# Router scores in a dense mixture stage: two products where there were three

### What does this kernel compute?

```python
scores = xf @ gate_w.T                                  # 8 experts
ew, ei = jax.lax.top_k(scores, 2)
ew = jax.nn.softmax(ew, axis=-1)
x1 = jax.nn.silu(jnp.einsum('td,ehd->teh', xf, w_gate))
x3 = jnp.einsum('td,ehd->teh', xf, w_up)
expert_out = jnp.einsum('teh,edh->ted', x1 * x3, w_down)
onehot = jax.nn.one_hot(ei, N_EXPERTS, dtype=ew.dtype)
comb = jnp.einsum('ta,tae->te', ew, onehot)
routed = jnp.einsum('te,ted->td', comb, expert_out)
shared = jax.nn.silu(xf @ sh_gate.T) * (xf @ sh_up.T) @ sh_down.T
sgate = jax.nn.sigmoid(xf @ se_gate_w.T)
return routed + sgate * shared
```

### What does the change do?

The two parts of the router weights are put side by side in one tile, `w_r[:, c, 0, :]` the high and `w_r[:, c, 1, :]` the low one. For each of 4 row tiles and 2 chunks of the contraction, the high rows are multiplied with both parts in one product of 20 columns, and the low rows with the high part in one of 10 columns, added onto the first 10. The two halves of 10 columns stay apart in PSUM, and VectorE adds them with a reduction where it had copied.

```diff
-        w_r, w_r_raw = pair("w_r", [P, KC, NR]), sb("w_r_raw", [P, KC, NR])
+        w_r, w_r_raw = sb("w_r", [P, KC, 2, NR], F32R), sb("w_r_raw", [P, KC, NR])
...
                 for i in range(TPB):
+                    at, rows = i * 2 * NR, slice(i * P, (i + 1) * P)
                     for c in range(KC):
-                        last = exact(ps_t[:, i * NR:(i + 1) * NR], lambda m: y_t[m][:, b % 2, c, i * P:(i + 1) * P],
-                                     lambda m: w_r[m][:, c, :], c == 0, c == KC - 1)
+                        nc.tensor.matmul(ps_t[:, at:at + 2 * NR], y_t[0][:, b % 2, c, rows],
+                                         w_r[:, c, :, :].rearrange("p k e -> p (k e)"), start=(c == 0), stop=False,
+                                         skip_group_check=True)
+                        last = nc.tensor.matmul(ps_t[:, at:at + NR], y_t[1][:, b % 2, c, rows], w_r[:, c, 0, :], start=False,
+                                                stop=(c == KC - 1), skip_group_check=True)
                 last.then_inc(t_full, 1)
...
                 dve.wait_ge(t_full, b * 4 + 3)
-                nc.vector.tensor_copy(scores[:, :, :], ps_t[:, 0:TPB * NR].rearrange("p (i e) -> p i e", e=NR)[:, :, 0:NE])\
-                    .then_inc(t_free, 1)
+                halves = ps_t[:, 0:TPB * 2 * NR].rearrange("p (i k e) -> p i e k", k=2, e=NR)[:, :, 0:NE, :]
+                nc.vector.tensor_reduce(scores[:, :, :], halves, AX_X, ALU.add).then_inc(t_free, 1)
...
-                nc.vector.tensor_copy(w_r[0][:, :, :], w_r_raw[:, :, :]).then_inc(r_ready, 1)
+                nc.vector.tensor_copy(w_r[:, :, 0, :], w_r_raw[:, :, :]).then_inc(r_ready, 1)
                 dve.wait_ge(r_ready, 1)
-                nc.vector.tensor_tensor(w_r[1][:, :, :], w_r_raw[:, :, :], w_r[0][:, :, :].bitcast(F32),
+                nc.vector.tensor_tensor(w_r[:, :, 1, :], w_r_raw[:, :, :], w_r[:, :, 0, :].bitcast(F32),
                                         ALU.subtract).then_inc(r_ready, 1)
```

### What did one profiled run look like?

How to read it: one execution, slowest core, us unless ns; L and a number is a source line. 1 busy time by engine, 2 the same in 40 slices (tenths; PEclk the granted TensorE clock), 3 DMA queues, 4 the chain that set the end, 5 groups by cost and what they waited for, 6 DMA issues and landing times. The chain is left out here.

```text
span 1038.3 us, 17900 instructions
## 1 busy us (share of the span) xinstructions
PE 957.4 (92%) x6076; PEld 766.7 (74%) x6076; DVE 605.2 (58%) x1972; ACT 495.7 (48%) x897; POOL 434.4 (42%) x410
## 2 busy tenths in 40 slices
PE   7899999997789999999992989999999789999997
PEld 5566766675589999999992656676767478888886
DVE  6677787877524444444444687786676235454535
ACT  7356556665104443433347265656666444333332
POOL 4453444425623223322336544554253544524233
PEclk9899999998889999999996899999999979999999
DMA  5443222201232333233104752624321010202111
GB/s 191 146 162 129 70 72 92 72 22 36 81 132 80 121 131 123 100 131 131 66 20 134 240 185 87 209 77 144 121 62 31 1 52 1 93 22 92 60 54 41
DMA packets 51968, 98.95 MB, mean 95 GB/s; under 512 B 7579, under 2 KB 23835, under 8 KB 51766
## 3 DMA queue, kind: packets, MB, share of 16 engines
q1 hardware_dynamic: 48822, 89.62, 25.5%
q0 software_dynamic: 3072, 8.39, 2.5%
HBM read 61.63 MB, written 36.36 MB: 94 GB/s over the span
## 5 line engine op out<-in xcount | busy, mean ns | idle before, releaser
L864 ACT ACTIVATE a_probs<-a_ps_b 128x512 f32<-128x512 f32 x320 | 187.7, 603 | 112.3 <-PE a_ps_b L936 109.8
L1181 DVE CUSTOM_DVE_ANT_0 a_masked_s<-a_ps_a,a_mask_f 128x512 f32<-128x512 f32 (+1 forms) x256 | 153.4, 620 | 83.2 <-PE a_ps_a L920 78.9
L920 PE MATMUL a_ps_a<-a_k_st,a_q_st 128*128 128x256 f32 (+3 forms) x512 | 191.6, 421 | 10.5 <-DVE a_nmax L1181 6.0
L529 POOL TENSOR_SCALAR_AFFINE_SELECT a_probs<-a_probs 128x512 f32<-128x512 f32 x128 | 80.5, 644 | 160.7 <-ACT a_probs L864 160.6
L920 PEld LDWEIGHTS a_ps_a<-a_k_st,a_q_st 128*128 128x128 f32 x512 | 95.9, 198 | 59.2 <-DVE a_nmax L1181 31.1
L936 PE MATMUL a_ps_b<-a_q_less,a_k_st 128*128 128x384 f32 (+3 forms) x512 | 134.0, 325 | 3.9 <-ACT a_probs L864 3.1
L1927 PE MATMUL exp_ps_o<-w_both,exp_h_hi 128*128 128x512 f32 x320 | 115.5, 402 | 0.0
L936 PEld LDWEIGHTS a_ps_b<-a_q_less,a_k_st 128*128 128x128 f32 x512 | 89.2, 192 | 29.4 <-ACT a_probs L864 18.3
L1845 ACT ACTIVATE exp_h_hi<-exp_ps_u 128x320 fp32r<-128x320 f32 x128 | 54.3, 438 | 87.2 <-PE exp_ps_u L1910 87.2
L2075 POOL TENSOR_TENSOR dense_h_lo<-dense_mixed,dense_h_hi 128x512 fp32r<-128x512 f32 x40 | 53.1, 1328 | 101.7 <-ACT dense_h_hi L2140 101.7
L1884 DVE SCALAR_TENSOR_TENSOR exp_h_lo<-exp_ps_u,exp_h_hi 128x320 fp32r<-128x320 f32 x128 | 61.4, 490 | 56.3 <-ACT exp_h_hi L1845 55.4
(11 more groups left out here) (290 smaller groups left out, 2127.4 us busy)
## 6 DMA issues: line engine op xcount, KB each, us to landing
w_raw<-in_m_w SPq DMA_DIRECT2D x16, 1024.0 KB, 5.6
scratch<-a_hi SPq DMA_DIRECT2D x24, 512.0 KB, 3.0
dense_mix_rows<-mix_rows SPq DMA_DIRECT2D x9, 768.0 KB, 6.3
scratch<-a_lo SPq DMA_DIRECT2D x24, 256.0 KB, 3.2
a_q_st<-scratch SPq DMA_DIRECT2D x64, 96.0 KB, 2.2
a_k_st<-scratch SPq DMA_DIRECT2D x64, 96.0 KB, 2.4
exp_rows<-dispatched SPq DMA_DIRECT2D x9, 640.0 KB, 3.9
dispatched<-kept_sub SPq DMA_DIRECT2D x9, 512.0 KB, 2.9
```

The costliest lines, as they stand in the source:

```text
L529: nc.gpsimd.affine_select(out=blocks, in_=blocks, compare_op=ALU.is_ge, fill=0.0, base=0, pattern=[[0, HPG], [1, P]], channel_multiplier=- ...
L864: nc.scalar.activation(probs[:, k, :], ps_b[k % B_BANKS][:, :], ACT.Exp, scale=scale).then_inc(exps, 1)
L920: last = nc.tensor.matmul(ps[:, at:at + wd], q_st[t % STACKS][:, h // PER_TILE, i * P:wd], k_st[t % STACKS][:, h, 0:wd], start=True, stop= ...
L1181: nc.vector.tensor_tensor_reduce(masked_s[n % 2][:, 0:wd], ps[:, 0:wd], mask_f[:, SEQ - wd:SEQ], -1.0, -NEG, ALU.add, ALU.min, nmax[:, t % ...
```

### What were the times without the change?

| what | value |
|---|---|
| time, median of 3 runs | 1039.01 us (1037.42 to 1040.25) |
| span of the profiled execution | 1038.3 us |
| its own time outside the profiler | not listed; the runs above stand beside it |
| TensorE busy (products) | 957.4 us, 92% of the span |
| TensorE weight loads busy | 766.7 us, 74% |
| VectorE busy | 605.2 us, 58% |
| ScalarE busy | 495.7 us, 48% |
| GpSimd busy | 434.4 us, 42% |

### What was expected?

The prediction took TensorE to bound the kernel where the change acts, busy for all 15.00 us from 860 to 875 us. Its sum was 1039.0 - 3.4 (products) - 0.5 (clock) = 1035.1 us, range 1032.3 to 1037.8 us.

### Faster or slower?

Change in run time: -0.75%.

The changed kernel takes 1030.51 us (median of 7 runs, 1028.74 to 1036.18) against 1039.01 us for the kernel before on the same chip (7 runs, 1037.32 to 1040.66). The ratio is 0.9925, with a 95% interval of 0.9906 to 0.9944.

The account below looks back on a forecast made before the run.

Parts of the forecast that it names:

- The products: In each batch's scores: 8 of 24 load-and-product pairs go at 0.1075 us, 20 columns costing what 10 do; four scores save 3.4 us.
- The clock: Behind the scores: a shorter score may spare a clock fall of about 1 us or only move it; counted as 0.5 us.
- The reduction: On VectorE: the 195 ns copy becomes a reduction about 0.1 us longer, off the path since TensorE uses scores some blocks later.
- the strongest way to the other side: Clock falls after all four scores: two more of 2.5 us each, plus a reduction delaying VectorE, leave about 1040.5 us.
- one spared fall: Behind the last score: six gate products took 2.46 us against 1.50 after the second; a shorter score may spare about 1 us.

### Why was the prediction right in its direction and wrong in its size?

**The main cause.** The gain comes mostly from the scores having 16 instead of 24 products of few columns in a row. With only that changed, and every tile in its old place, the kernel took 1032.38 us against 1038.29: 5.9 us less by the medians and 5.3 by the ratio (3.4 to 7.2), where the whole change gave 8.5 and 7.8. 3.6 us of it are the products themselves; the rest is TensorE's clock, which no longer falls behind the scores. A smaller part of the whole gain comes from tiles that moved by 32 bytes. The profiles give the parts more sharply than the times, though each is one execution: from the first gate product of the dense stage to the end of the span it is 205.0 us before, 204.1 with the new layout of the weights alone, and 197.0 in the changed kernel. So 0.9 us came with the layout and 7.1 with the shorter scores, 3.6 for their products and 3.5 for the clock.

**The products: right.** The prediction counted 8 pairs of a weight load and a product fewer a score at 0.1075 us, 3.4 us in all, and took a product of 20 columns for as dear as one of 10. The traces show 2.59 and 1.70 us a score, four times 0.89 or 3.6 us, and 0.12 us for a piece of 20 columns beside 0.11 for one of 10. It reached the end, as argued from TensorE being busy for 15.00 us of 15: with 8 products of 256 columns put back ahead of each score the kernel took 1034.40 us, 3.9 us more than the changed one, where 4 x 8 x 0.1175 makes 3.8.

**The clock: the term that was mis-sized.** The prediction saw that the products behind one score were slow, and counted 0.5 us, since a shorter score might only move the fall; the profiles show 3.5 us. It read the fall behind the last score and did not look for others: the kernel before has three in the stage, granted clock 0.57, 0.57 and 0.63 of full speed over stretches of 4 to 4.6 us, which is time at 1.2 GHz between times at 2.4. Ahead of the first and the third, TensorE had made 24 products of 10 columns one after the other; ahead of the second it had waited and made few products, shortly after the first. The changed kernel has none of the three. With 24 such products in a row the profiles show three falls in every placement tried (old, new, the turned rows alone moved); with 16 they show none in the old or the new one.

A row of 24 does not bring a fall each time: in the four profiles with such rows 9 of the 16 scores have one that begins in their last microsecond or about 1 us behind it, and in the three with 16 in a row none of the 12. The fall behind the waits is another matter. It came too when the 24 products were spread between wide ones, so it needs no row, and why the changed kernel is spared it is not shown.

The pair that tells it most plainly has the new placement and 24 products a score in both: with 8 extra ones of 10 columns within the score the falls were back and the time was 1036.36 us; with 8 extra ones of 256 columns ahead of it there were none and it was 1034.40 us. The wide extras themselves take 4 x 8 x (0.1175 - 0.111) or 0.2 us longer, so by these medians the clock is worth about 2.2 us. The two were timed on different occasions, and by their ratios to the kernel before, which ran beside each, it is 1.6 us, with an interval that holds zero: it is the falls in the profiles that tell the two apart, not the times. (The stage began at full clock in the profile of the wide extras and at half clock in that of the narrow ones, so the two profiles are not alike in this; but the changed kernel's own profile began at half clock, as the one of before did, and shows no fall either.)

Where all three falls come, the clock costs 0.43 + 1.54 + 1.58 or 3.55 us. Whether every execution has them is not shown: the run times put the clock at about 2 us, but their intervals hold 3.5 too. Where each execution's clock was read, the mean granted clock was 0.960 or less in 52 of 84 executions of the kernels with 24 in a row (the kernel before among them), and in 1 of 28 with 16. That fits falls that hang on the row, but does not count them, since this mean also moves with the clock ahead of the stage: the kernel with the turned rows alone moved had all three falls at a mean of 0.963.

The Trainium skill, page "TensorE: Matmul & The Clock Gate", section "What's actually happening", says that the clock is set "based on how busy the PE has been recently" and that the moment of a change differs between runs of the same kernel. No kernel was profiled twice here, so the second is not shown; near it comes that the last of the three falls lay behind the fourth score in the kernel before and behind the third with the layout alone changed. On the first the trace agrees in part: ahead of one fall TensorE had waited, but during a score the profile shows it busy without a break (2.90 us of 2.90 from 962.2 us in the kernel before), and falls follow all the same.

**The placement: a term that was missing.** The prediction had no term for the layout of the weights. With the weights in one tile and 24 products as before, a block of the stage lasts 4.14 us instead of 4.20; with the changed kernel's 16 products and 32 bytes of padding it is 4.20 again. Over 40 blocks that is at most 2.4 us, but TensorE waits more elsewhere, for the rows that GpSimd makes 1.3 instead of 0.6 us; what is left from the stage's first gate product to the end is the 0.9 us above. The times agree, and do not show it by themselves: the layout alone gave 0.7 us by its ratio, with an interval from 3.0 less to 1.6 more, and putting the padding in cost 1.9 us by the medians (1032.38 against 1030.51) and 2.5 by the two ratios to the kernel before, whose intervals overlap. That the distances change is shown; the size in time is shown to within 2 us only.

The three parts in the profiles, 3.6, 3.5 and 0.9 us, make 8.0 us; measured were 7.8 by the ratio and 8.5 by the medians.

**The reduction: right in its size, not quite in its place.** It takes 233 ns where the copy took 195, 0.04 us more instead of the estimated 0.1. The prediction put it off TensorE's path, as its result is used some blocks later only. Behind the first score of the changed kernel that does not hold: ScalarE is held up until VectorE has reduced the scores and chosen the experts, and TensorE waits 1.0 us for ScalarE's work on the gate product (from 840.8 to 841.8 us), so 0.04 us of the reduction counts there. Behind the other three scores the chain does not run through it. What the prediction named as the strongest way to the other side, falls of the clock after all four scores, did not come. The nearest to it is the changed kernel with its row of 24 put back, which has falls behind three of the four.

**The range** reached down to 1032.3 us, 6.7 us below the kernel before. The products and one spared fall make 4.4 of these in the prediction's own prices. The three falls and the placement bring it to 8.0, beyond the range, and neither stood in the sum.

### What carries over to other kernels?

Where TensorE is the bound, read the granted clock behind every stretch of small products, not behind one of them: products of few columns cost their own time, and a row of them can cost the wide ones behind it time as well. Taking a third of them out of each such row gave 7.1 us in the profiles here, where their own time is 3.6. When the times are too noisy to separate two parts of a gain, compare the profiles from a fixed instruction at the start of the stage to the end. When a change alters the size of a tile, compare the distance of products in code that was not touched before putting the whole gain down to the edit, and run the edit with padding that puts the later tiles back.

### What did the runs show of the hardware that was not expected?

- 32 bytes of placement change the distance of products of 512 columns from 233 to 227 ns, in the same instructions. Moving the turned rows alone gave 226 to 232 ns for most up products, 236 for the one under which the next stationary tile is another one, and 120 instead of 118 for products whose own tiles kept their place within 64 bytes. The Trainium skill, page "SBUF — State Buffer", section "Who interferes with whom", gives the moving operand and the weight load read ports of their own, independent of one another. If so, one would look for the cause elsewhere; no run here shows what it is.
- Small products seem to hold the clock down when it is low, too: with four of them behind each up product of the stage's first block, the half clock lasted until 848.5 us, over 15 us, against less than 6 with the same products in a row behind the block. This is one profile. The kernel took 1040.00 us against 1039.02, so the spreading gained nothing.
- A row of 24 pairs of a weight load and a 10-column product (2.6 us), during which the profile shows TensorE busy throughout, had a fall of the granted clock to 1.2 GHz at its end or about 1 us behind it in 9 of 16 cases; a row of 16 pairs (1.7 us) had none in 12.
